# Row norms of a perceiver kernel: taken in two halves of four row tiles instead of one pass over eight

**Profile.** How to read it: one execution, slowest core, us unless ns; L and a number is a source line. 1 busy time by engine, 2 the same in 40 slices (tenths; PEclk the granted TensorE clock), 3 DMA queues, 4 the chain that set the end, 5 groups by cost and what they waited for, 6 DMA issues and landing times.

```text
span 921.7 us, 19210 instructions
## 1 busy us (share of the span) xinstructions
PE 770.4 (84%) x7500; PEld 565.6 (61%) x7500; DVE 558.3 (61%) x1239; ACT 380.7 (41%) x991; POOL 253.6 (28%) x305
## 2 busy tenths in 40 slices
PE   1899998699999988996457999976989986966997
PEld 1588886456666667664344667655468753643876
DVE  6477776524544643874625788765747744248567
ACT  1367766023232321453233777740335542321453
POOL 3455475140000000300014555521055500203252
PEclk9999999799999989998788999986999997978899
DMA  5221130200001200020011111004000000001011
GB/s 179 69 60 36 36 110 1 97 21 21 21 23 53 84 1 1 24 69 34 11 38 34 45 36 36 24 2 155 1 1 0 0 2 1 1 1 46 18 35 51
DMA packets 25898, 34.16 MB, mean 37 GB/s; under 512 B 3536, under 2 KB 16992, under 8 KB 25824
## 3 DMA queue, kind: packets, MB, share of 16 engines
q1 hardware_dynamic: 25824, 33.13, 11.7%
HBM read 32.07 MB, written 1.05 MB: 36 GB/s over the span
## 4 chain that ended last, share of the span: by engine, by line
PE 61%; DVE 19%; ACT 12%; issue 4%; DMA 2%; SPq 1%; DVEq 0%; ACTq 0%
PE psum L1106 8%; ACT L1p L834 7%; PE psum L332 5%; PE psum L1135 5%; PE psum L71 4%; PE psum L72 3%; PE psum L73 3%; PE psum L425 3%; PE psum L765 3%; PE psum L1757 2%; PE psum L755 2%; PE psum L1658 2%; PE psum L778 2%; PE psum L1161 2%; PE psum L704 2%
## 5 line engine op out<-in xcount | busy, mean ns | idle before, releaser
L834 ACT ACTIVATE L0p<-psum,L0nm 128x256 f32<-128x256 f32 x128 | 59.0, 473 | 41.2 <-DVE L0nm L868 41.2
L834 ACT ACTIVATE L1p<-psum,L1nm 128x256 f32<-128x256 f32 x128 | 59.0, 473 | 31.9 <-DVE L1nm L868 31.9
L1106 PE MATMUL psum<-xn_feat,a_w 128*128 128x512 f32 x128 | 59.9, 622 | 3.3 <-DMA a_wp<-in_L_attn_pos 2.7
L283 PE MATMUL psum<-identity,xn_tok 128*128 128x128 f32 x80 | 20.4, 429 | 41.1 <-DVE xn_tok L234 40.5
L1880 POOL TENSOR_SCALAR f_inv_back<-f_inv_top,f_winv 128x4 f32<-128x4 f32 x2 | 0.6, 276 | 187.6 <-DVE f_back L601 187.6
L1457 POOL TENSOR_TENSOR n_qd<-q_feat,head_rows 128x512 f32<-128x512 f32 x32 | 34.1, 1086 | 48.6 <-PE psum L1487 26.9
L868 DVE TENSOR_REDUCE L1nm<-psum 128x1 f32<-128x256 f32 (+1 forms) x96 | 42.8, 501 | 6.1 <-PE psum L755 6.0
L1106 PEld LDWEIGHTS psum<-xn_feat,a_w 128*128 128x128 f32 x128 | 24.5, 197 | 33.0 <-issue 30.5
L868 DVE TENSOR_REDUCE L0nm<-psum 128x1 f32<-128x256 f32 (+1 forms) x96 | 42.8, 501 | 1.4 <-PE psum L755 1.3
L283 PEld LDWEIGHTS psum<-identity,xn_tok 128*128 128x128 f32 x80 | 15.2, 220 | 45.8 <-DVE xn_tok L234 26.7
L1301 DVE TENSOR_REDUCE a_nm<-psum 128x8 f32<-128x512 f32 x16 | 11.0, 686 | 53.3 <-PE psum L1169 53.3
(11 more groups left out here) (314 smaller groups left out, 2223.8 us busy)
## 6 DMA issues: line engine op xcount, KB each, us to landing
L0ctx<-in_ctx SPq DMA_DIRECT2D x16, 256.0 KB, 2.7
ahead_ctx<-in_ctx SPq DMA_DIRECT2D x16, 256.0 KB, 2.7
L1ctx<-in_ctx SPq DMA_DIRECT2D x16, 256.0 KB, 2.6
a_w<-in_L_attn_w SPq DMA_DIRECT2D x8, 385.5 KB, 2.9
f_raw<-in_w_t SPq DMA_DIRECT2D x8, 256.0 KB, 3.4
x_tok<-in_x SPq DMA_DIRECT2D x2, 512.0 KB, 4.6
a_wo<-in_L_attn_out_kernel SPq DMA_DIRECT2D x1, 1024.0 KB, 7.2
m_up_raw<-in_L_ffn_W SPq DMA_DIRECT2D x8, 128.0 KB, 2.1
```

Of the source, the lines that this page charges most:

```text
L283: ins = pe.transpose(bank(k)[:, m, h * P:(h + 1) * P], c.xn_tok[:, 2 * k + h, m * P:(m + 1) * P], c.identity[:])
L834: ins = act.activation(probs[slot][:, i, :], c.psum[:, i, 0:NKV], ACT.Exp, bias=neg_max[:, slot, i:i + 1], accum_out=row_sum[:, slot, i:i ...
L1106: ins = pe.matmul(bank, w[slot][:, a, k, :], xin[:, k, n * BANK:(n + 1) * BANK], start=(k == 0), stop=(k == DC - 1))
```

**Timings so far.**

| what | before |
|---|---|
| median time, 3 runs | 921.15 us (920.95 to 921.84) |
| profiled execution: time / span | 923.74 us / 921.7 us |
| TensorE clock granted, mean | 0.933 |
| PE busy | 770.4 us (84%) |
| DVE busy | 558.3 us (61%) |
| ACT busy | 380.7 us (41%) |
| POOL busy | 253.6 us (28%) |
| chain that ended last | PE 61%, DVE 19%, ACT 12%, issue 4%, DMA 2%, SPq 1% |

**Task.**

```python
def _layernorm(x, axis=-1, eps=1e-05):
    m = jnp.mean(x, axis=axis, keepdims=True)
    v = jnp.var(x, axis=axis, keepdims=True)
    return (x - m) / jnp.sqrt(v + eps)
...
    x = x + _L0_xattn_ref(_layernorm(x, axis=-1), ctx_1024, ...)   # norm 0
    x = x + _L0_attn_ref(_layernorm(x, axis=-1), ...)              # norm 1
    x = x + _L0_ffn_ref(_layernorm(x, axis=-1), ...)               # norm 2
    x = x + _L1_xattn_ref(_layernorm(x, axis=-1), ctx_1024, ...)   # norm 3
    x = x + _L1_attn_ref(_layernorm(x, axis=-1), ...)              # norm 4
    x = x + _L1_ffn_ref(_layernorm(x, axis=-1), ...)               # norm 5
    return x
```

**Change tried.** Two halves.

`finish` takes a half. It waits for the statistics of four tiles, aggregates them, runs the chain of 11 instructions over four columns instead of eight, and returns the four tiles, which `_normalize` then writes. `follow` does half 0 at tile 4, behind the addition of tile 4 and the statistics of tile 3, and half 1 where all eight were done before. The semaphores' counts follow: `aggr_done` and `rstd_chain` go up twice in a norm.

```diff
-    def finish(self, dve, pieces=1):
+    def finish(self, dve, half, pieces=1):
+
         c, use = self.c, self.use
-        dve.wait_ge(self.stats_done, TT * (use + 1))
-        for t in range(TT):
+        tiles = range(TT // 2 * half, TT // 2 * (half + 1))
+        dve.wait_ge(self.stats_done, TT * use + tiles[-1] + 1)
+        for t in tiles:
             ins = dve.bn_aggr(c.mean_var[:, t, :], c.stats[:, t, 0:pieces, :])
         ins.then_inc(self.aggr_done, 1)
-        dve.wait_ge(self.aggr_done, use + 1)
-        inverse_root(dve, c, slice(0, TT), self.chain, self.STEPS * use, 1.0, EPS)
+        dve.wait_ge(self.aggr_done, 2 * use + half + 1)
+        inverse_root(dve, c, slice(tiles[0], tiles[-1] + 1), self.chain, self.STEPS * (2 * use + half), 1.0, EPS)
+        return tiles
...
         if t:
             self._tile(dve, t - 1)
+        if t == TT // 2:
+            self._normalize(dve, 0)
         if t == TT - 1:
             self._tile(dve, t)
-            self._normalize(dve)
+            self._normalize(dve, 1)
...
-    def _normalize(self, dve):
+    def _normalize(self, dve, half):
         c = self.c
-        self.rows.finish(dve)
-        for t in range(TT):
+        for t in self.rows.finish(dve, half):
             dve.tensor_scalar(c.xn_tok[:, t, :], c.x_tok[:, t, :], c.mean_var[:, t, 0:1],
                               c.rstd[:, t:t + 1], ALU.subtract, ALU.mult).then_inc(c.sem("xn_ready"), 1)
```

**After the run.** The edit cost 1.2% of the run time.

The kernel became slower: 932.49 us (932.40 to 935.14) against 921.5 us (920.95 to 923.46), ratio 1.0122, 95% interval 1.0099 to 1.0146. The prediction had the side right (slower), but it gave 925.5 us with a range up to 928.5 us: the loss, 11.0 us, is two and a half times the 4.4 us that it forecast.

What follows compares the result with a forecast made beforehand. What binds between sublayers differs, so the prediction summed over five norms: 6.8 - 2.6 - 0.5 + 1 = +4.7 us. As some of the transfers' delay may be taken up, it said 925.5 us, between 921.5 and 928.5 us.

Steps and rivals of the forecast that it cites:

- Norms 1 and 4, forecast +6.8 us: Paths to the next sublayers: transfers issued after all eight additions go 3.4 us later in both norms, +6.8 us.
- Norm 0, forecast +1 us: Little is hidden before tile 4, and the first half's normed tiles fall beside GpSimd's work: +1 us, an estimate.
- Norm 3, forecast -2.6 us: Half 0 hides in VectorE's idle time; four tiles remain behind the last chain, turning paced by TensorE ends 2.6 us earlier.
- Norm 5, forecast -0.5 us: Path through VectorE: a second chain of 2.2 us against half the tiles, slow beside GpSimd: -0.5 us.
- The rival of the prediction: Transfers of norms 1 and 4 cost 1 us each, norms 0, 3, 5 gain: 918.2 us; chance of over 0.2% faster 0.06.

**Why the prediction had the side right and the size wrong.**

The main cause of the loss is the place of half 0 (the first four tiles, with a chain of their own) in norms 1 and 4. It stands in front of additions 5 to 7 on VectorE, the eighth addition comes 3.4 us late, and the loads of the next sublayer, issued behind it, are what TensorE waits for. These two norms account for about 7 of the 11 us. With these two norms alone in halves, TensorE started on the new weights about 3.6 us later at each, and the kernel took 929.58 us against 922.78 us, ratio 1.0048 (1.0018 to 1.0079). With all five in halves, both chains kept, and only half 0 of these two norms moved behind addition 7, it took 924.99 us, ratio 1.0022 (0.9994 to 1.0051), where the changed kernel has 1.0122 and, timed again, 1.0129.

What failed in the prediction are two terms of its sum, norm 0 and norm 3, and the clock, which it put at nothing. Step by step, where the prediction summed what each norm would cost or give; in a distance of a trace "one pass" stands for the mean of the kernels that leave that norm alone, "halves" for the mean of those that split it.

- Norms 1 and 4, forecast +6.8 us (half 0 costs 3.9 us, 0.5 us are caught up, the transfers go later by the rest): right. From the end of the projection to the first product with the new weights it is 14.4 us against 10.9 us in norm 1 and 16.2 us against 12.7 us in norm 4, together +7.0 us.
- Norm 0, forecast +1 us: mis-sized, it is +2.8 us (the first product on the split context at 33.5 us against 30.6 us; with norm 0 alone in halves the kernel took 2.5 us more, 0.3 to 4.6). The forecast put the cost on half 0's tiles running slow beside GpSimd. They do, 4.37 us for four instead of 1.38 us, but that is no added loss: in one pass GpSimd's work falls on the chain, which takes 8.0 us instead of 2.2 us. Beside GpSimd VectorE loses 5.8 us in the kernel before and 6.0 us with norm 0 alone in halves. The step that failed is that it gave the second chain no price of its own here: nothing hides it, and the last normed tile ends 2.2 us later (23.5 us against 21.2 us). The query projection then starts 1.8 us later and takes 1.1 us more, as two to four of its first products follow one another at 0.85 us instead of 0.43 us, where in one pass it is none to two.
- Norm 3, forecast -2.6 us: half 0 does hide where VectorE idles, but the size was off and a term was missing. The query projection starts 1.9 us earlier. The 2.6 us do not come out of the row that they were taken from: eight turning products fewer, at 3.25 us for 14, are 1.9 us. That this is what was measured is in part luck, for the turning is not paced by TensorE: half 1's four tiles fall beside GpSimd's work, take 3.41 us, and TensorE waits for them. Then the clock moves: TensorE runs the projection at a mean of 0.79 instead of 0.88 (+1.0 us), falls back to half (0.50 granted from 507.8 to 514.6 us in the changed kernel, the 1.2 GHz level) inside the attention (+1.6 us), stays at full clock (2.4 GHz) at its end where it used to fall (-3.1 us), and is at half clock for longer again in the gate projection (+1.2 us). Net -1.2 us in this stretch of the traces. The prediction had no term for the clock at all. The whole time does not show the gain: with norm 3 alone in halves the kernel took 924.73 us against 922.78 us, -0.8 to +4.4 us.
- Norm 5, forecast -0.5 us: within 0.2 us of nothing in the traces (-0.1 us on the means), and alone in halves a ratio of 1.0013 (0.9985 to 1.0041). Four tiles fewer beside GpSimd do pay for the second chain there, but no more.

With these sizes the sum is 7.0 + 2.8 - 1.2 - 0.1 = +8.5 us instead of +4.7 us. Both comparisons measured more, 1.22% and 1.29% or 11 to 12 us (the intervals begin at 9.1 and 8.7 us). The cause of the last 3 us stays open, and it is not shown that they need one of their own: by their whole times the kernels with norms 1 and 4, norm 3, norm 0 and norm 5 alone in halves took 4.4, 1.8, 2.5 and 1.2 us more, 9.9 us together, each uncertain by some 2.5 us to either side.

In the traces the clock is the first suspect. From the first product behind norm 1 to the last addition ahead of norm 3, where nothing was changed, it is 296.2 and 295.2 us in the two profiles of the changed kernel, and 291.3 to 292.6 us in the five others taken in these runs. The stretch's second part is a feed-forward of 140 us at a mean clock of 0.89 in the longer ones, and of 135.9 us at 0.92 in one of the others. But the kernel before shows the longer form as well: its one profiled execution took 923.74 us, 2.6 us over its median of 921.15 us, and had 296.3 us there. And another stretch, from the query projection behind norm 4's gate to the end, varies more than that, with no order by the norms that were split: 270.7 us in the kernel before, 271.9 and 275.4 us in the changed kernel, 277.9 us with norm 3 alone and 277.3 us with norm 0 alone in halves, 272.0 to 273.0 us in the other three. Windows of 15 us in it, from the two profiles of the changed kernel (start:end, length, busy us of each engine, then the mean granted clock, DMA share, GB/s):

```profile
695.00:710.00 15.00, 13.29 (x122) 10.54 (x121) 10.54 (x20) 7.21 (x17) 7.65 (x10) 0.89 0.01 1
```

```profile
695.00:710.00 15.00, 13.29 (x95) 10.84 (x98) 9.03 (x16) 4.82 (x12) 5.96 (x7) 0.66 0.00 0
```

Whether the halves push the kernel into slower placings of the clock, or these profiles fell so by chance, one or two traces of a kernel cannot tell. The Trainium skill, "TensorE: Matmul & The Clock Gate", Part 1, says that a clock gate watches how busy the array has been and that the same kernel warms up at different points from run to run. The trace agrees: the same kernel was granted 0.89 in one execution and 0.66 in the other in the windows above.

The rival of the prediction, 918.2 us with transfers that cost only 1 us each, failed at that step: there was no slack. The transfer behind norm 1 took 7.3 us before and after, and the first product with the new weights came 3.5 us later at both norms.

On VectorE beside GpSimd the Trainium skill, "SBUF — State Buffer", section "SBUF: two separate sides", says that they share a pair of ports as an exclusive lock, which a VectorE instruction takes if it runs in a 2-port mode, or if it reads two tensors of SBUF while GpSimd reads SBUF too, and whoever comes second waits for the whole instruction. The trace of norm 0 agrees: with GpSimd's instructions at 1.27 us, a step that takes 0.17 us elsewhere took 1.19 us.

**What to carry to other kernels.**

Before work is put into the middle of a loop on one engine, ask what hangs on the loop's last pass: here a count of eight additions released the weight loads, and 3.9 us of early work ahead of them cost 3.5 us twice, though the data that it made ready was never what TensorE waited for. The same work behind the last addition was free at both places. Splitting a chain of tiny dependent instructions does not halve it, since a step on four columns took the same 0.17 us as one on eight: the split adds a whole chain of 2.2 us. Norms 1 and 4 hide it when half 0 stands behind the last addition, norm 3 hides it where VectorE idles, and norm 0 has no place to hide it. And where two engines get in each other's way, compare the total loss before and after: in norm 0 it only moved from the chain to the tiles.

**What was unexpected of the hardware.**

TensorE's clock makes a saving of a few us neither stay nor add up. A start 1.9 us earlier behind norm 3 was followed, in four kernels alike, by about +1.0, +1.6, -3.1 and +1.2 us in stages that were not changed, as the granted clock in the first three went from 0.88 to 0.79, from 1.00 to 0.65 and from 0.72 to 1.00 (windows with norm 3 alone in halves). That these follow from the earlier start is the pattern of four kernels against four; no run moved the start by other means. And an unchanged feed-forward took 135.9 to 140.0 us from profile to profile.
